# Gated cross-attention with a mixture of experts on one core: two LayerNorms and two residual updates between the attention block and the token block

### Which function is being tuned?

```python
x = x + tanh(g_xattn) * xattn(layernorm(x), ctx)      # O = layernorm(softmax(q k / 16) v) * g + b
                                                      # O = O + gelu(O @ Wo.T)
h = layernorm(x)
x = x + tanh(g_ffn) * (h + mlp(h, shared) + sum over the 2 chosen experts of weight * mlp(h, expert))
```

### Which lines change?

On GpSimd, the gain and offset of the last batch stand ahead of the reciprocal root of chunk 0. The reciprocal root of chunk 1 goes from the attention block to the start of GpSimd's part of the token block. On VectorE, attention ends with the statistics of both chunks and the normalisation of chunk 0; the normalisation of chunk 1 and the bases of both chunks stand in the token block, behind two small memsets and ahead of the first routing.

```diff
@@ attention, GpSimd, step(t)
                     if has(t + 4):
                         rstd_and_shift(t + 4)
+                    if has(t - 1):
+                        o_gain(t - 1)
                     if t == B:
                         lead_rstd(nc, pool, m, 0)
-                    if has(t - 1):
-                        o_gain(t - 1)
                     if has(t + 1):
...
                         max_rows(t + 1, 0)
-                    if t == B:
-                        lead_rstd(nc, pool, m, 1)
                     if has(t - 1):
                         add_to_x(t - 1)
@@ attention, VectorE, last_steps(t, clips)
                     if t == B:
                         dve.wait_ge(x_added, CB * LEADS)
-                        for lead in (lead_statistics, lead_normalise, lead_base):
-                            for c in range(LEADS):
-                                lead(nc, dve, m, c)
+                        for c in range(LEADS):
+                            lead_statistics(nc, dve, m, c)
+                        lead_normalise(nc, dve, m, 0)
@@ tokens, VectorE
         nc.vector.memset(run[0][:, :], 0.0)
         nc.vector.memset(run_b[:, :], 0.0)
+        lead_normalise(nc, dve, m, 1)
+        for c in range(LEADS):
+            lead_base(nc, dve, m, c)
         over_chunks(step)
@@ tokens, GpSimd
         for c in range(NC + 2):
-            if LEADS <= c < NC:
+            if 1 <= c < NC:
                 lead_rstd(nc, pool, m, c)
             if c > 1:
                 scatter(c - 2)
```

### What does the profiler show before the change?

One profiled execution on the slowest core, in us unless ns is written; L12 is line 12 of the kernel. 1 busy time (PEld: TensorE's weight loads), 2 busy tenths in 40 slices (PEclk: granted clock), 3 DMA queues, 4 the chain that ended last, 5 costly groups with the idle time before them and its releaser, 6 DMA issues. The chain is left out here.

```text
span 1046.8 us, 21206 instructions
## 1 busy us (share of the span) xinstructions
PE 954.5 (91%) x7492; PEld 651.1 (62%) x7492; DVE 640.1 (61%) x1954; ACT 506.4 (48%) x934; POOL 578.0 (55%) x875
## 2 busy tenths in 40 slices
PE   2589999999999999999999847999899999999992
PEld 1367777777777777777776525666556566566561
DVE  4277878787878777777877564888623233233231
ACT  0356676767666676767675345766212112112110
POOL 2544656565656565656564451655713655655654
PEclk8799999999999999999999776999999999999997
DMA  6254443535353535443434002221133454665522
GB/s 202 76 153 129 123 129 102 150 99 137 95 152 103 135 104 139 117 123 114 126 111 134 26 2 86 79 69 40 50 96 78 102 131 96 129 143 118 113 64 22
DMA packets 109535, 109.77 MB, mean 105 GB/s; under 512 B 41192, under 2 KB 96384, under 8 KB 109434
## 3 DMA queue, kind: packets, MB, share of 16 engines
q1 hardware_dynamic: 77280, 99.79, 34.6%
q0 software_dynamic: 30720, 7.92, 5.5%
q10 hardware_dynamic: 1434, 0.75, 0.3%
HBM read 70.60 MB, written 44.71 MB: 110 GB/s over the span
## 5 line engine op out<-in xcount | busy, mean ns | idle before, releaser
L688 DVE TENSOR_REDUCE score_max<-max_ring 100x1 f32<-100x361 f32 x512 | 265.8, 525 | 118.6 <-PE max_ring L1015 118.0
L538 POOL TENSOR_TENSOR q_stacked<-minus_max_T,quarter_rows_bf 32x800 bf16<-32x800 bf16 x64 | 97.1, 1517 | 186.0 <-ACT minus_max_T L879 186.0
L841 ACT ACTIVATE probs<-scores 121x800 f32<-121x800 f32 x189 | 158.0, 836 | 38.8 <-PE scores L1036 36.3
L1015 PE MATMUL max_ring<-k_stacked,q_stacked 96*100 96x361 bf16 x512 | 166.8, 331 | 2.6 <-DVE score_max L688 2.0
L1708 POOL DMA_INDIRECT out<-y,output_row x64 | 126.7, 1980 | 26.4 <-issue 26.4
L1799 ACT ACTIVATE expert_silu<-gate_psum 128x500 f32<-128x500 f32 (+1 forms) x48 | 28.1, 585 | 202.0 <-PE up_psum L1746 170.3
L1064 PE MATMUL sum_bank<-probs,v 120*32 120x100 f32 (+1 forms) x3072 | 107.1, 257 | 5.0 <-ACT probs L841 4.7
L1036 PE MATMUL scores<-q_stacked,k_stacked 128*121 128x200 bf16 x756 | 101.8, 258 | 0.0
L1064 PEld LDWEIGHTS sum_bank<-probs,v 120*32 120x32 f32 (+1 forms) x3072 | 64.1, 110 | 58.6 <-ACT probs L841 35.6
L1002 PE MATMUL ring<-wv,ctx_over_std_T 128*120 128x256 f32 (+1 forms) x384 | 97.7, 378 | 0.0
L1686 POOL TENSOR_TENSOR expert_carrier<-eps 1x1 f32<-1x1 f32 x94 | 34.8, 469 | 104.9 <-DMA out<-y,output_row 43.1
(11 more groups left out here) (209 smaller groups left out, 1768.4 us busy)
## 6 DMA issues: line engine op xcount, KB each, us to landing
k_stacked<-k_rows SPq DMA_DIRECT2D x96, 180.5 KB, 3.4
k_rows<-k_hi_and_lo SPq DMA_DIRECT2D x32, 361.0 KB, 2.9
ctx_raw<-in_ctx SPq DMA_DIRECT2D x32, 360.0 KB
q_stacked<-q_of_pairs_rows SPq DMA_DIRECT2D x96, 100.0 KB, 2.7
expert_rows_weighted<-zeros SPq DMA_DIRECT2D x16, 503.9 KB
rows<-expert_rows_weighted SPq DMA_DIRECT2D x16, 503.9 KB
q_of_pairs_rows<-q_of_pairs SPq DMA_DIRECT2D x32, 200.0 KB, 1.9
expert_gate<-in_w_gate SPq DMA_DIRECT2D x16, 352.0 KB, 5.7
```

The lines of the kernel that those rows point to most:

```text
L538: nc.gpsimd.tensor_tensor(qt[b % 4][MAX, slots(k), :, :], mT[MAX, :].unsqueeze(1).to_broadcast([32, HH, LQ]) .rearrange("p (g i) q -> p g ...
L688: nc.vector.reduce_max(mx[b % 2][:, h:h + 1], mring[h % 2][0:LQ, 0:LK], axis=X).then_inc(max_emptied[h % 2], 1)
L841: nc.scalar.activation(probs[u % 2][0:KN[u % KT], :, :].rearrange("p (c h) q -> p c (h q)", c=2), score_banks(b, u)[0:KN[u % KT], :, 0:4 * ...
L1015: nc.tensor.matmul(mring[i][0:LQ, 0:LK], qt[b % 4][ALL, 2 * g + k, i, :], kt[b % 4][ALL, 2 * g + k, :], start=True, stop=True).then_inc(ma ...
```

### How long did it take before?

| what | value |
|---|---|
| median of 3 runs | 1047.88 us (1046.49 to 1050.74) |
| the profiled execution: time, span | 1048.5 us, 1046.8 us |
| TensorE busy | 954.5 us (91%) |
| VectorE busy | 640.1 us (61%) |
| GpSimd busy | 578.0 us (55%) |
| ScalarE busy | 506.4 us (48%) |
| mean granted TensorE clock | 0.958 of full speed |

### Faster or slower?

The edit hardly moved the run time (-0.41%).

| | before | after |
|---|---|---|
| median of 20 runs | 1047.99 us | 1044.25 us |
| lowest, highest | 1042.75, 1051.64 us | 1039.35, 1047.46 us |
| ratio of the times, 95% interval | | 0.9959 (0.9947 to 0.9972) |
| the profiled execution's span | 1046.8 us | 1043.7 us |

The change makes the kernel 0.41% faster: 4.3 us by the ratio (2.9 to 5.6 by its interval), 3.7 us by the medians.

A forecast was written before the change was run, and what follows sets the result against it. No engine was taken as full; the attention block's slowest engine, VectorE (628.31 us), set its end, with the last output (625.90 us) as rival. 1047.9 less 4.7 gave 1043.2 us, range 1040.3 to 1046.3.

The forecast's parts named there:

- the old end: End of the attention block before the change, set by VectorE's second base at 628.31 us.
- the output's later figure: Last batch's output in attention: through near 623.6 us if GpSimd's offset is held, taken as the end, 4.7 us earlier.
- GpSimd's small addition: Last batch's offset on GpSimd: the small addition took 1.15 us while VectorE added the second chunk to x.
- the prediction's early figure: Last batch's output in attention: with the gain first, starting near 617.35, it ends near 622.5 us.
- a wait of 6.82 us: Token block's opening: VectorE idled 6.82 us ahead of the first logits, room for 4.63 us of normalisation and bases.
- The stages behind start 4.7 us sooner: After attention: later stages start 4.7 us sooner and do the same work, so the gain should reach the end.

The follow-up runs named there:

- the eighth: The kernel before with only GpSimd's order changed: last batch's gain and offset ahead of chunk 0's reciprocal root; ratio 1.0004 (0.9984 to 1.0023).
- the repeat: The changed kernel run once more, unaltered, for a second trace; first gate product at 26.20 us, shared product of chunk 0 in 2.76 us.

### Why was the prediction right, and where one step missed?

**The time.** 1043.2 us was predicted and 1044.25 measured, inside the range of 1040.3 to 1046.3; a change within 0.5% was given the highest chance, and it is 0.41% by the ratio of the times (0.9959, interval 0.9947 to 0.9972).

**The main cause.** The gain starts with TensorE's last product of attention, which ends 3.41 us earlier once GpSimd takes the last batch's gain ahead of its wait for statistics. TensorE's code for the token block is there about 5 us behind that product, as far as the traces show it: an instruction packet lands, and 1.4 to 1.5 us later the block's transposes go on. Their bulk starts 3.62 us earlier, and the first gate product of the shared MLP 3.63 us earlier (3.88 in a second trace). Moving VectorE's normalisation and bases out of the block is what lets this earlier code be used. Either edit alone measured no difference. With GpSimd's new order alone the kernel took 1.0004 of the time before (0.9984 to 1.0023): VectorE held the block until 16.5 us behind its last copy of the attention sums (an instruction that no edit touches, and from which all times here count), and the transposes then ran without a pause. With the moves out of the block alone it took 0.9998 (0.9979 to 1.0017): the last batch's output still ended at 14.4 us, the instruction with which TensorE closes its part of the block came only at 15.6, and TensorE stood another 2.42 us behind its first transpose. In the traces of those two the first gate product came 1.45 and 0.52 us earlier, which their times are too coarse to show. The two together give more than the sum, because the start is the later of two events and each edit moves one.

**The block's end: right in size, another engine last.** The prediction had VectorE finish first and the last output near 4.7 us ahead of the old end; it took the output's later figure because VectorE might hold GpSimd's small addition. Measured, the block's last work ends 4.58 us earlier, but it is VectorE's. GpSimd's offset was not held (0.72 us), so the output took the prediction's early figure, 11.03 us behind the copy of the sums where its 622.5 us of the old trace is 11.04. VectorE's addition to x came up beside GpSimd's offset instead and took 1.65 us for 1.25 before, and the normalisation behind it 1.91 for 1.75, which puts its end at 12.27. That the size fits is in part luck: a hold was allowed for on GpSimd, and it fell on VectorE. The Trainium skill (SBUF — State Buffer, section Who interferes with whom) says that a VectorE instruction with two inputs in SBUF contends with a GpSimd instruction that reads SBUF, and that the one that comes first blocks the other. The trace agrees in the direction: the addition that started 0.15 us into the offset grew by 0.40 us, less than the 0.57 us that were left of the offset, and GpSimd's next small operation, which fell into the addition, took 1.18 us against 0.20 in the token block.

**The moved work in the opening: right.** The prediction let VectorE's normalisation and bases and GpSimd's reciprocal root just fit into a wait of 6.82 us. They took less, and 2.44 us of the wait is left. With both bases left out of the program that wait was 4.47 us, and the first gate product came within 0.1 to 0.3 us of where two traces of the change have it.

**"The stages behind start 4.7 us sooner": the step that failed.** The prediction passed the whole gain of the block's end on to the token block. About 1 us of it was lost there: 0.35 us between the end of the block's last work and TensorE's first transpose of the next, which came 1.16 us behind it instead of 0.81, and 0.6 us in the pause behind that transpose, 1.84 us for 1.23. The 0.35 us are VectorE's own: its closing instruction of the block, for which the next block waits, came 0.80 us behind its last work instead of 0.47, and in both traces 1.42 us behind the landing of an instruction packet. The old trace showed that pause as time in which TensorE waited for nothing of the kernel's; the prediction read the block's end as the only thing that the next block starts from. Seven traces with that pause put its end 4.7 to 5.3 us behind TensorE's last attention product, although the first transpose moved between 13.3 and 17.7 us; with the loads of the first two experts' weights held back until the transposes were done, it was no shorter (2.08 us). The measured time alone could not tell that this step missed: the 4.3 us of the ratio have an interval of 2.9 to 5.6, which holds both the 4.7 us that were forecast and the 3.6 that came through.

**What stays open.** That the pause is a wait for code is read from the order of events: in seven traces with a pause the transposes go on 1.41 to 1.52 us behind the landing of one instruction packet, and in the eighth, where that packet landed 3.8 us before the first transpose, there is no pause. No run loaded the code earlier, and what makes these packets start when they do was not tried. A run in which VectorE's end was held 1.29 us later moved the first transpose by only 0.5 to 0.6 us and left the pause at 1.56 us, so it leans the same way without proof.

**From the opening to the end.** In the profiled pair the 3.63 us are 2.66 us at the shared MLP's last product. Two shifts of TensorE's granted clock lie between. It rose from 1.2 to 2.4 GHz 4.13 us behind the first gate product before and 2.76 us behind it after; four of these products take 3.02 us at the lower level and 1.51 at the upper, so by an estimate from these rows that gave some 0.7 us. Then one group of products took 4.44 us for 2.76 at the lower level. In a second trace of the same kernel it took 2.76, and 4.18 us were left at that last product, so that loss is no part of the change. The span's gain of 3.1 us in that pair is 1.95 ahead of the change, 2.66 in this stretch and -1.5 in the experts' part. The first and the last of these are in work that the change left alone (in the second trace of the same kernel the work ahead took 3.02 us more than in the first), and swings of this size fit the range of single runs (1039.35 to 1047.46 us).

### What carries over to other kernels?

Where a program passes from one block of code to the next, ask for each engine when its own last instruction was through, not only when the block was: here the engine that starts the next block went on only behind a packet of instructions. An "issue" gap just behind an engine's first instruction of a block is a row to price: here it is part of why two edits measured nothing alone and 4 us together. Count stretches of two traces from a shared instruction ahead of the change, for here the work ahead of it had already moved by 1.95 us.

### What did the runs show of the hardware?

TensorE went on with the token block's transposes 4.7 to 5.3 us behind its last product of attention, in seven traces with starts of the block that differ by over 4 us; an instruction packet of 16.4 KB lay between, and from its landing it was 1.41 to 1.52 us. With the block starting 7 us behind the product, and 3.8 us behind that landing, there was no pause.

An engine can be late for the end of a block in the same way. TensorE's closing instruction came 1.44 to 1.46 us behind the landing of a packet on the same queue, in eight traces, and VectorE's 1.42 us behind the landing of an 8 KB packet on another, before and after.

The granted TensorE clock fell in one trace and not in another of the same kernel. These are two stretches of the shared product of chunk 0 in the first trace of the change (the length, the busy time of PE, PEld, DVE, ACT and POOL, then PEclk, the granted clock as a share of full speed, and the DMA's share and GB/s):

```profile
648.24:650.00 1.76, 1.76 (x8) 1.28 (x7) 1.57 (x18) 1.55 (x3) 1.40 (x2) 0.71 0.28 82
650.00:652.50 2.50, 2.50 (x7) 1.66 (x6) 1.75 (x4) 2.49 (x3) 1.95 (x2) 0.52 0.29 82
```

and two in the repeat:

```profile
651.40:652.70 1.30, 1.30 (x8) 1.01 (x7) 1.18 (x16) 1.08 (x3) 0.99 (x2) 1.00 0.28 76
652.70:654.00 1.30, 1.30 (x7) 0.96 (x6) 1.20 (x6) 1.29 (x2) 0.99 (x2) 1.00 0.31 89
```

In the first trace it fell within the first of these stretches (0.71 is a mean of both levels) and was at the lower level, 1.2 GHz, in nearly all of the second (0.52); in the repeat it was at 2.4 GHz throughout. TensorE had stood for 1.86 us ahead of it in the first and 1.85 us in the repeat, so these rows don't say what released the fall; it cost 1.7 us (4.44 less 2.76).
